# Graph layer with edge rows from a gather: 50 of 1523 chunks loaded row by row from SyncE's and ScalarE's queues

## The edit

In 50 quads (29 of them, every twelfth from 44 on, by SyncE; 21, every sixteenth from 53 on, by ScalarE) the fourth chunk is not gathered by GpSimd. SyncE or ScalarE loads its 128 rows of P one at a time, each by a DMA of 512 bytes with its place in a register: SyncE 11 rows in each of 12 rounds, beginning 13 quads ahead, ScalarE 8 rows in each of 16 rounds, beginning 22 quads ahead. A round is a turn of the loop over quads. The places, 50 rows of 128, are read from `src` once in six strided DMAs and multiplied by 512 once on VectorE, so that the registers hold bytes; table and destination are addressed as bytes. The place in the ring is awaited as before, and line 719 also waits for these rows. The small tile `raw_stats` now shares space with `sums_u`.

```diff
+ROW = 4 * HID
+SP_ROWS, SP_STEP, SP_AHEAD = 11, 12, 13
+ACT_ROWS, ACT_STEP, ACT_AHEAD = 8, 16, 22
+SP_QUADS = range(44, QUADS - 2, SP_STEP)
+ACT_QUADS = range(53, QUADS - 2, ACT_STEP)
+BY_ROW = [*SP_QUADS, *ACT_QUADS]
...
+        def gathers_of(n):
+            return 0 if n < RAW else chunks_of(n) - (n in BY_ROW)
...
+        def load_rows(eng, n, quads, rows, ahead, loaded):
+
+            for i, q in enumerate(quads):
+                first = rows * (n + ahead - q)
+                if 0 <= first < 128:
+                    k, to = BY_ROW.index(q), min(128, first + rows)
+                    if first == 0:
+                        eng.wait_ge(u_psum, q - RING + 1)
+                    _, starts = nc.values_load_multi_w_load_instructions(
+                        row_at[k:k + 1, first:to], engines=[eng.engine], min_val=0, max_val=(NODES - 1) * ROW,
+                        skip_runtime_bounds_check_because="src holds nodes")
+                    for p, at in zip(range(first, to), starts):
+                        eng.dma_start(g[p:p + 1, slot(q), 3 * HID:4 * HID].bitcast(U8),
+                                      p_bytes[bass.ds(at, ROW)].rearrange("(o e) -> o e", o=1)).then_inc(loaded[i % 2], 16)
...
             load_edges(dst, dst_i, dst_in)
+            for quads, step in ((SP_QUADS, SP_STEP), (ACT_QUADS, ACT_STEP)):
...
+                    sp.dma_start(row_at[k:k + len(part), :], edges[:, 0, 3, :],
+                                 allow_slow_non_contiguous=True).then_inc(row_at_in, 16)
...
                     sp.dma_start(qw[:, k, :], q_table[bass.ds(firsts[n % 8], WIN), :]).then_inc(window_in[k], 16)
+                    load_rows(sp, n, SP_QUADS, SP_ROWS, SP_AHEAD, rows_by_sp)
...
-                for j in range(chunks_of(n)):
+                for j in range(gathers_of(n)):
                     nc.gpsimd.indirect_dma_start(
...
                     if n >= 1:
                         copy_sums(n - 1)
+                    load_rows(act, n, ACT_QUADS, ACT_ROWS, ACT_AHEAD, rows_by_act)
...
+            dve.wait_ge(row_at_in, 96)
+            nc.vector.tensor_scalar(row_at[:, :], row_at[:, :], float(ROW), None, ALU.mult).then_inc(row_at_done, 1)
...
+                for quads, loaded in ((SP_QUADS, rows_by_sp), (ACT_QUADS, rows_by_act)):
+                    if n in quads:
+                        dve.wait_ge(loaded[quads.index(n) % 2], 2048 * (quads.index(n) // 2 + 1))
                 nc.vector.tensor_tensor(rows_n, z_bank[n % 3][:, 0:w], rows_n, ALU.add).then_inc(z_done, 1)
```

More of the change, by code:

```diff
@@ L8 @@
 I32 = mybir.dt.int32
+U8 = mybir.dt.uint8
 ALU = mybir.AluOpType
@@ L100, in gnn_kernel @@
         stats = sb("stats", [NP, NT, 6])
-        raw_stats = sb("raw_stats", [128, 4 * RAW, 6])
         two, diff, var, rstd, shift_n = (sb(n, [NP, NT]) for n in ("two", "diff", "var", "rstd", "shift_n"))
@@ L111, in gnn_kernel @@
         sums_u = sb("sums_u", [HID, 2, WIN])
+        raw_stats = sums_u[:, :, :].rearrange("p k w -> p (k w)")[:, 0:24 * RAW].rearrange("p (j s) -> p j s", s=6)
         NE = QT * QE
@@ L130, in gnn_kernel @@
         idx_raw = sb("idx_raw", [128, 4 * RAW], I32)
+        row_at = sb("row_at", [len(BY_ROW), 128], I32)
         src_e = sb("src_e", [128, QT * 512], I32)
@@ L185, in gnn_kernel @@
         v_zero, columns_done = sems("v_zero columns_done")
+        row_at_in, row_at_done, *rows_by = sems(
+            "row_at_in row_at_done rows_by_sp0 rows_by_sp1 rows_by_act0 rows_by_act1")
+        rows_by_sp, rows_by_act = rows_by[0:2], rows_by[2:4]
         gathered = [sem(f"gathered{k}") for k in range(RING)]
@@ L238, in slot @@
             return n % RING
+        def gathers_of(n):
+            return 0 if n < RAW else chunks_of(n) - (n in BY_ROW)
         def rows_landed(n):
-            return 64 * (n // RING - (slot(n) < RAW)) + 16 * chunks_of(n)
+            return 16 * sum(gathers_of(k) for k in range(slot(n), n + 1, RING))
+        p_bytes = p_table.rearrange("n h -> (n h)").bitcast(U8)
+        def load_rows(eng, n, quads, rows, ahead, loaded):
[11 more added lines that the diff above has]
+                                      p_bytes[bass.ds(at, ROW)].rearrange("(o e) -> o e", o=1)).then_inc(loaded[i % 2], 16)
         def first_nodes(eng, n):
@@ L315, in _ @@
             load_edges(dst, dst_i, dst_in)
+            for quads, step in ((SP_QUADS, SP_STEP), (ACT_QUADS, ACT_STEP)):
+                inside = sum(q < 128 for q in quads)
+                for part in (quads[:inside], quads[inside:-1], quads[-1:]):
+                    k, to = BY_ROW.index(part[0]), step if len(part) > 1 else 1
+                    edges = src[QE * part[0]:QE * (part[-1] + to)].rearrange(
+                        "(i s e c) -> i s c e" if part[0] < 128 else "(i s c e) -> i s c e", s=to, c=4, e=128)
+                    sp.dma_start(row_at[k:k + len(part), :], edges[:, 0, 3, :],
+                                 allow_slow_non_contiguous=True).then_inc(row_at_in, 16)
             sp.wait_ge(zeroed, 1)
@@ L332, in fast @@
                 stores = 0
+                sp.wait_ge(row_at_done, 1)
                 for n in range(QUADS):
@@ L527, in fast @@
             def fast():
+                act.wait_ge(row_at_done, 1)
                 for n in range(QUADS + 1):
```

## The computation

```python
h = jnp.maximum(_layernorm(x, axis=-1), 0.0)
e = jnp.concatenate([h[src_idx], h[dst_idx]], axis=1)
m = jax.nn.relu(e @ W1 + b1) @ W2 + b2
s = jax.ops.segment_sum(m, dst_idx, num_segments=n_nodes)
cnt = jax.ops.segment_sum(ones, dst_idx, num_segments=n_nodes)
x = x + s / jnp.maximum(cnt, 1.0)[:, None]
```

## Baseline

| what | value |
|---|---|
| time, median of 3 runs | 1984.68 us (1983.36 to 1984.71) |
| profiled execution, its own time | 1983.56 us |
| its span in the trace | 1981.7 us |
| GpSimd busy | 1482.0 us (75%) |
| TensorE busy, matmuls | 1461.2 us (74%) |
| VectorE busy | 956.2 us (48%) |
| ScalarE busy | 372.2 us (19%) |
| mean granted TensorE clock | 0.858 |
| DMA, mean rate | 76 GB/s |

### Its profile

The page is one execution under the profiler, slowest core; times in us unless marked ns, Lnnn a source line. Parts: engine busy times, 40 slices in busy tenths (PEclk is TensorE's granted clock), DMA queues, the critical chain, the costliest instruction groups (busy, mean ns, idle before and its releaser), DMA issues.

```text
span 1981.7 us, 26300 instructions
## 1 busy us (share of the span) xinstructions
PE 1461.2 (74%) x9419; PEld 1226.4 (62%) x9555; DVE 956.2 (48%) x2066; ACT 372.2 (19%) x897; POOL 1482.0 (75%) x1572
## 2 busy tenths in 40 slices
PE   5889977777767776777676777676767776677776
PEld 4778866556656665656565666565656665565665
DVE  9677744444444444444444444444444444444444
ACT  3633211111111111111111111111111111111111
POOL 6777777777777777777777777777777777777775
PEclk9999978887888888888888877878888888888878
DMA  7832222222222222222222222222222222222222
GB/s 184 243 81 76 77 67 65 67 66 67 67 66 67 65 67 68 64 78 66 67 67 65 68 76 66 68 66 66 77 66 67 66 77 67 66 67 77 65 66 54
DMA packets 135416, 149.72 MB, mean 76 GB/s; under 512 B 33936, under 2 KB 109495, under 8 KB 135283
## 3 DMA queue, kind: packets, MB, share of 16 engines
q0 software_dynamic: 50016, 101.22, 19.8%
q1 hardware_dynamic: 84703, 46.54, 8.3%
q10 hardware_dynamic: 564, 0.23, 0.1%
HBM read 131.80 MB, written 16.07 MB: 75 GB/s over the span
## 4 chain that ended last, share of the span: by engine, by line
POOL 40%; PE 22%; issue 17%; DMA 12%; DVE 8%; DVEq 0%; another core or an unknown queue 0%; ACT 0%; ACTq 0%
POOL g L397 40%; DMA g<-p_table,src_e 12%; PE bank L945 9%; PE bank L936 3%; PE bank L960 3%; PE bank L952 3%; DVE work L706 3%; PE bank L827 2%; DVE acc L725 1%; DVE g L719 1%; DVE hs L604 1%; DVE stats L588 1%; PE bank L928 1%; PE bank L970 1%; PE bank L871 0%
## 5 line engine op out<-in xcount | busy, mean ns | idle before, releaser
L397 POOL DMA_INDIRECT g<-p_table,src_e x1523 | 1442.0, 947 | 464.4 <-issue 416.6
L719 DVE TENSOR_TENSOR g<-bank,g 128x512 f32<-128x512 f32 x391 | 269.9, 690 | 892.5 <-DMA g<-p_table,src_e 865.7
L945 PE MATMUL bank<-work,g 128*128 128x128 f32 x3126 | 540.3, 325 | 0.0
L520 ACT ACTIVATE g<-g 128x512 f32<-128x512 f32 x391 | 246.1, 629 | 1481.6 <-DVE g L719 1481.6
L945 PEld LDWEIGHTS bank<-work,g 128*128 128x128 f32 x3126 | 454.0, 223 | 77.3 <-issue 72.8
L952 PE MATMUL bank<-work,ones 128*1 128x128 bf16 x1563 | 163.6, 230 | 401.1 <-DVE acc L725 400.9
L952 PEld LDWEIGHTS bank<-work,ones 128*1 128x1 bf16 x1563 | 83.7, 85 | 473.7 <-DVE acc L725 454.9
L936 PEld LDWEIGHTS bank<-work 128*128 128x128 f32 x2086 | 334.4, 228 | 18.1
L936 PE MATMUL bank<-work 128*128 128x128 f32 x2086 | 328.2, 309 | 11.7 <-issue 8.3
L706 DVE TENSOR_TENSOR work<-bank,rel_e 128x512 f32<-128x512 f32 x391 | 266.1, 681 | 0.0
L700 DVE TENSOR_SCALAR work<-bank,rows_f 128x512 f32<-128x512 f32 (+1 forms) x261 | 193.9, 743 | 59.8 <-remote 30.6
(11 more groups left out here) (89 smaller groups left out, 377.1 us busy)
## 6 DMA issues: line engine op xcount, KB each, us to landing
work<-q_table SPq DMA_DIRECT2D x391, 64.0 KB
g<-p_table,src_e POOLq DMA_INDIRECT x1523, 2.5
p_table<-g SPq DMA_DIRECT2D x12, 448.0 KB
q_table<-work SPq DMA_DIRECT2D x12, 448.0 KB
out_dram<-xs SPq DMA_DIRECT2D x5, 448.0 KB
xs<-in_x_dram SPq DMA_DIRECT2D x2, 672.0 KB
xs<-in_x_dram SPq DMA_DIRECT2D x1, 784.0 KB
acc<-in_src_dram SPq DMA_DIRECT2D x1, 768.0 KB
```

Of the source, the lines that this page charges most:

```text
L397: nc.gpsimd.indirect_dma_start(out=g[:, slot(n), j * HID:(j + 1) * HID], out_offset=None, in_=p_table, in_offset=bass.IndirectOffsetOnAxis ...
L520: nc.scalar.activation(g[:, slot(n), 0:w], g[:, slot(n), 0:w], ACT.Relu).then_inc(r_done, 1)
L719: nc.vector.tensor_tensor(rows_n, z_bank[n % 3][:, 0:w], rows_n, ALU.add).then_inc(z_done, 1)
L945: last = nc.tensor.matmul(u_bank[n % 2][:, 0:WIN], g[:, slot(n), HID * c:HID * (c + 1)], member[:, n % MEMBERS, c, :], start=c == 0, stop= ...
```

## On the chip

Change in run time: +24.2%.

| what | before | after |
|---|---|---|
| time, median of 8 runs each | 1983.37 us | 2462.71 us (2461.1 to 2463.98) |
| ratio, 95% interval | 1 | 1.2415 (1.2401 to 1.2428) |
| profiled execution, its span | 1981.7 us | 2461.2 us |
| GpSimd busy | 1482.0 us (75%) | 1429.5 us (58%) |
| granted TensorE clock, mean | 0.858 | 0.782 |

The change made the kernel slower by 479 us. GpSimd did get its 50 gathers off the list, but it no longer sets the end. These are lines of the page of after: the chain that ended last, by engine and by line, and then groups of instructions. Lines 441, 771 and 564 answer to lines 397, 719 and 520 of the earlier trace rows.

A forecast was written before the change was run, and what follows sets the result against it. GpSimd's 1523 gathers were taken to bound the loop. The kernel's 1984.7 us less 62.6 us for 50 gathers gave 1922 us, plus about 1 us for longer landing: 1923 us, range 1919 to 2010 us.

The forecast's parts named there:

- the price of a row on SyncE: SyncE's row loads: estimated 0.36 us per row with register load and step, 11 x 0.36 + 0.45 = 4.4 us per round.
- The window: SyncE's window transfer in each round: put at 0.45 us beside the eleven rows.
- The way to the other side: SyncE's round: at 0.5 us per row it takes 6.0 us, windows come late, end near 2330 us; chance of slower 0.33.
- 349 rounds: SyncE's rounds with row loads in the slower case: 349 of 6.0 us, begun near 180 us.
- a margin of a tenth of a round: SyncE's slack: its round of 4.4 us against the loop's average of about 4.84 us.
- 50 gathers off GpSimd's list: GpSimd's gathers: 50 x 1.252 = 62.6 us saved, all on the path that sets the end.
- The forecast for ScalarE: ScalarE's round: 0.63 + 0.25 us of work and 8 x 0.36 = 2.9 us of issues, 3.8 us, under 4.84.
- The smaller transfers: Row DMAs beside the gathers: may delay a gather's landing, latency paid once at the end, about 1 us.

## Review

### Why the prediction was wrong

The forecast was 1923 us, 3% faster; measured were 2462.71 us, 24% slower than 1983.37.

**The main cause.** SyncE, which loads the windows that TensorE needs for every quad, was given rounds of 6.41 us, where GpSimd's gathers need 4.84. A round is one window (0.67 us with its steps), one load of 11 places into registers (2.46 us in eight of twelve rounds, 1.36 to 1.66 in the others) and 11 issues (0.32 us each, 3.5 in all). The windows came late, TensorE waited 713 us for them, and GpSimd waited 425 us for the places that TensorE frees. The 348 rounds took 2229 us, 486 more than at the 5.01 us per quad of the kernel before, and the measured loss is 479. With constant places, so without SyncE's register loads and with as many transfers, the kernel took 1918.58 us, 3.1% less than the 1979.94 of the kernel before beside it. With real places but eight rows per round instead of 11 it took 1926.44 us, 2.7% less than 1979.57.

**The step that failed: the price of a row on SyncE.** It was put at 0.36 us "with register load and step", so a round at 4.4 us and under GpSimd's. The issue and its step were sized nearly right, 0.32 us. The register load was hidden in the few hundredths that were left, and measured 0.22 us per row in most rounds, so 0.54 us per row. The window was a smaller miss, 0.67 us against 0.45; without the load a round would be 3.5 + 0.67 = 4.2 us and would still have fitted. The rows that were read could not show the load: they were DMA issues, and register loads are not counted as busy. The trace before did have them, though. The view of SyncE's line that loads the quads' first nodes, where their windows begin (line 246), shows eight words per load (count: ns min/median/max):

```profile
L246 SPq TENSOR_LOAD <-base_i x49: 520/524/955, 105.9 to 1895.6; - x49
```

At that price 11 words would cost some 0.72 us (an estimate, 11/8 of 0.524), and a round about 4.2 + 0.72 = 4.9 us, against 4.84. That row would have taken the whole margin, and yet it would not have told the size of the loss: the load of 11 words that begins off a 16-byte boundary costs 2.46 us, and SyncE's loads of first nodes took at most 0.96. With SyncE's places moved so that every load begins at a multiple of 16 bytes, the load took 1.37 us in the median and the kernel 2180.79 us, so the place where the loads begin is 282 us of the loss (one run). The Trainium skill has a figure for such loads: its page "DMA: Bandwidth & Descriptors", section "Latency and other measured facts", gives a floor of about 600 ns for a tensor_load. The trace agrees only roughly: eight words took 0.52 us in the kernel before, under that floor, and 0.73 us in the changed kernel with eight rows per round. It is no price for more words either, since 11 took 1.36 or 2.46 us.

**The way to the other side was named, with the wrong weight.** The prediction's counter-case was a row at 0.5 us, rounds of 6.0 us and an end near 2330 us. That was the mechanism, with a row at 0.54 us instead. It was read from four windows that took 1.98 us, in which no register load stands between the issues, so it came near for another reason. It had no place in the range, which ended at 2010 us. It also counted 349 rounds, where 29 chunks of 12 are 348, which changes little. The sum itself said that the outcome hung on a margin of a tenth of a round; beyond it each 0.1 us per round costs 35 us over 348 rounds, so a miss there soon leads far above the range.

**What held.** 50 gathers off GpSimd's list are worth 50 x 1.252 = 62.6 us when GpSimd sets the pace: 61.4 us were measured with constant places, 53.1 with SyncE cut to eight rows per round (43 gathers, 53.8 by the sum), 25.6 with ScalarE's 21 chunks alone (26.3). The forecast for ScalarE held: a turn with eight rows took 3.69 us from relu to relu, where 3.8 had been forecast. The smaller transfers did no harm to the gathers either: from issue to landing a gather took 2.5 us in the median before and after.

**Why it cost so much although both queues prefetch.** Rows loaded 13 quads ahead and windows eight ahead can even out single late rounds. They do nothing for a queue whose average round, 6.41 us, is longer than the loop's 4.84.

### What to carry to other kernels

Before moving work to a queue that "only issues", add up its whole round, register loads included, and compare it with the pace of the loop; a queue that also feeds the loop becomes its limit when its round is longer than the loop's. Ask the trace for the loads by their line, since the page counts them nowhere as busy, and size the batch so that the sum leaves a clear margin: eight rows per round (3.7 to 3.9 us) gave 53 us, eleven (6.41 us) lost 479. Let every batch of values for registers begin at a multiple of 16 bytes in SBUF.

### What the runs showed of the hardware

The price of one register load from SBUF goes by where it begins, which was not expected. A word here is one place, 4 bytes:

| words, start | us | us per word |
|---|---|---|
| 8, at a multiple of 32 bytes (SyncE; ScalarE) | 0.73; 0.73 | 0.09 |
| 11, at a multiple of 16 bytes (SyncE) | 1.36 | 0.12 |
| 11, elsewhere (SyncE) | 2.46 | 0.22 |
| 7, elsewhere (SyncE) | 1.66 | 0.24 |

When only the places were moved, to starts at multiples of 16 bytes in another tile, the median of SyncE's loads fell from 2.46 to 1.37 us. The tile is not the reason, since the aligned loads from the old one took 1.36 us. A start at a multiple of 8 bytes is not enough: the load at word 22 took 2.47 us (at 653.73 us), and of the loads of eleven in the stretch read only those at words 0, 44 and 88 were cheap. Three words beyond eight cost 0.63 us, nearly as much per word as those of a load that begins elsewhere, which looks as if whole aligned groups were fetched together; no run shows how.

The eight-word loads of first nodes took 0.52 us in the kernel before, the eight places 0.73. The difference goes with the row issues on the same queue, not with the tile. The very same loads of first nodes, with ScalarE's chunks alone (so no rows on SyncE) and then with rows on both queues:

```profile
L279 SPq TENSOR_LOAD <-base_i x49: 520/525/939, 114.8 to 1866.2; - x49
L279 SPq TENSOR_LOAD <-base_i x49: 520/782/1516, 115.4 to 2416.5; - x49
```

In the median they took 0.76 to 0.78 us in every run in which SyncE issues rows, with constant places too. What makes the load longer there stays open.

An issue of a single row of 512 bytes holds SyncE's queue some two thirds as long as one of 128 such rows: 0.23 us against 0.33 to 0.36. From one row to the next, with its step, it is 0.32 us.
